# First attention of a two-layer macaron transformer: the row-score steps in another order

## What was changed

`ROW_STEPS` lists (query tile, 512-key chunk). The twelve pairs stay the same, their order becomes another.

```diff
         TILE_STEPS = [(qc, kt) for qc in range(2) for kt in range(4 * qc + 4)]
-        ROW_STEPS = [(qt, kc) for qt in range(QT) for kc in range(qt // 4 + 1)]
+        ROW_STEPS = [(3, 0), (2, 0), (1, 0), (0, 0), (7, 1), (6, 1), (5, 1), (4, 1), (4, 0), (5, 0), (6, 0), (7, 0)]
         T_GROUP = 2 * len(TILE_STEPS)
```

## The computation

```python
x = x + 0.5 * _L0_ffn_ref(_layernorm(x), ...)
x = x + _L0_attn_ref(_layernorm(x), Wq, Wk, Wv, Wo)      # this one
x = x + 0.5 * _L0_ffn_ref(_layernorm(x), ...)
x = x + 0.5 * _L1_ffn_ref(_layernorm(x), ...)
x = x + _L1_attn_ref(_layernorm(x), ...)
x = x + 0.5 * _L1_ffn_ref(_layernorm(x), ...)

# in _L0_attn_ref, after the rotary embedding of q and k
scores = jnp.einsum('bhqd,bhkd->bhqk', q, k) / math.sqrt(hd)
scores = scores + causal[None, None]
probs = jax.nn.softmax(scores, axis=-1)
ctx = jnp.einsum('bhqk,bhkd->bhqd', probs, v)
```

## Where the time went without the edit

| | before |
|---|---|
| three runs, us | 2889.46, 2859.10, 2820.82 |
| median, us | 2859.1 |
| profiled execution, us | 2821.34 |
| its span, us | 2819.5 |
| mean granted TensorE clock | 0.952 |
| TensorE busy over the span | 2564.2 us (91%) |
| VectorE busy | 1877.1 us (67%) |
| ScalarE busy | 1368.4 us (49%) |
| row-score reductions (line 1282), 384 | 195.8 us, mean 552 ns, 66.0 us idle before them |
| exponents (line 1249), 192 | 154.6 us, mean 811 ns, 121.2 us idle before them |

### Its profile

How to read it: one execution, slowest core, us unless ns; L and a number is a source line. 1 busy time by engine, 2 the same in 40 slices (tenths; PEclk the granted TensorE clock), 3 DMA queues, 4 the chain that set the end, 5 groups by cost and what they waited for, 6 DMA issues and landing times. The chain is left out here.

```text
span 2819.5 us, 51077 instructions
## 1 busy us (share of the span) xinstructions
PE 2564.2 (91%) x17384; PEld 2138.3 (76%) x17384; DVE 1877.1 (67%) x3962; ACT 1368.4 (49%) x2422; POOL 547.6 (19%) x365
## 2 busy tenths in 40 slices
PE   3985999959899999996999999999999599999999
PEld 3963555448788888885788877878878588888888
DVE  4566786366677776764666767767777667767773
ACT  3421565634454444453555555555555344544453
POOL 1000000030333442412010010010000414424420
PEclk9986897879999999997999999999999799999999
DMA  4035242010000000000000000000000100000000
GB/s 152 0 85 133 36 56 28 2 60 0 30 1 30 30 15 15 0 1 19 20 20 1 19 19 0 19 19 0 19 30 1 60 0 30 1 30 30 0 0 30
DMA packets 18956, 73.51 MB, mean 26 GB/s; under 512 B 3328, under 2 KB 8192, under 8 KB 15616
## 3 DMA queue, kind: packets, MB, share of 16 engines
q1 hardware_dynamic: 18816, 71.78, 8.9%
HBM read 61.02 MB, written 10.49 MB: 25 GB/s over the span
## 5 line engine op out<-in xcount | busy, mean ns | idle before, releaser
L316 PEld LDWEIGHTS ps<-w,hid 128*128 128x128 f32 x5376 | 698.7, 191 | 65.8 <-DVE rb L386 22.8
L316 PE MATMUL ps<-w,hid 128*128 128x256 f32 x5376 | 720.5, 284 | 9.4 <-DVE rb L386 6.2
L291 PE MATMUL ps<-xT,w 128*128 (+1 forms) x2688 | 707.7, 399 | 0.0
L460 DVE TENSOR_TENSOR hid<-gel,hid 128x512 fp32r<-128x512 f32 x448 | 438.9, 990 | 365.8 <-ACT hid L357 355.7
L351 ACT ACTIVATE gel<-ps,b 128x512 f32<-128x512 f32 x448 | 307.4, 687 | 613.5 <-issue 594.1
L291 PEld LDWEIGHTS ps<-xT,w 128*128 128x128 f32 x2688 | 482.5, 191 | 79.6
L357 ACT ACTIVATE hid<-gel 128x512 fp32r<-128x512 f32 x448 | 272.7, 621 | 0.0
L740 PE MATMUL ps<-pT,v_sb 128*128 128x512 f32 (+3 forms) x1152 | 261.4, 357 | 3.4 <-DVE pT L843 3.4
L713 PE MATMUL ps<-k_sb,q_sb 128*128 128x512 f32 (+3 forms) x1152 | 251.4, 351 | 1.5 <-DVE q_sb L860 1.4
L832 DVE TENSOR_REDUCE negmax<-ps 128x1 f32<-128x128 f32 (+7 forms) x256 | 191.7, 751 | 72.8 <-PE ps L716 71.7
L1282 DVE TENSOR_REDUCE nmx<-ps 128x1 f32<-128x512 f32 (+3 forms) x384 | 195.8, 552 | 66.0 <-PE ps L1149 38.4
(11 more groups left out here) (111 smaller groups left out, 3111.0 us busy)
## 6 DMA issues: line engine op xcount, KB each, us to landing
wraw<-in_wffn SPq DMA_DIRECT2D x11, 2048.0 KB, 7.6
xb<-in_w_a SPq DMA_DIRECT2D x8, 1280.0 KB, 5.5
qk_dram<-rope_hl SPq DMA_DIRECT2D x16, 512.0 KB, 3.0
xT<-qk_dram SPq DMA_DIRECT2D x60, 128.0 KB, 8.1
xb<-in_wffn SPq DMA_DIRECT2D x3, 2048.0 KB, 12.1
qk_own<-qk_dram SPq DMA_DIRECT2D x36, 128.0 KB, 6.6
x<-in_x SPq DMA_DIRECT2D x4, 512.0 KB, 5.6
rot<-in_rot SPq DMA_DIRECT2D x1, 2048.0 KB, 18.7
```

The lines of the kernel that those rows point to most:

```text
L291: last = nc.tensor.matmul(ps[:, HPS + j % 4, :], w[par][:, wp, 0, k * HIDDEN + j * PART:k * HIDDEN + (j + 1) * PART], xT[:, xp, k, bass.ds ...
L316: last = nc.tensor.matmul(y_ps[:, t, :], hid[:, hp, j % 4, t * PART:(t + 1) * PART], w[par][:, wp, 1, j * DIM:(j + 1) * DIM], start=j == 0 ...
L460: nc.vector.tensor_tensor(hid[:, 1, j % 4, :], gel[:, j % 4, :], hid[:, 0, j % 4, :].bitcast(f32), ALU.subtract).then_inc(low_done, 1)
```

## Expected

The prediction took TensorE to bound the first attention, busy 96.82 us of 100. Column widths 0, late reductions +0.5 and short words -0.75 us in each of eight groups gave -2 us: 2859 - 2 = 2857 us, range 2818 to 2888.

## On the chip

Run time went up by 1.5%.

| | before | after |
|---|---|---|
| median of 10 runs, us | 2850.59 | 2895.54 |
| lowest and highest, us | 2820.82, 2897.98 | 2857.74, 2927.63 |
| profiled execution, us | 2821.34 | 2888.46 |
| mean granted TensorE clock, profiled execution | 0.952 | 0.924 |

The ratio after to before is 1.015, 95% interval 1.0078 to 1.0222: slower, by some 43 us. Ratios here leave out the executions that are over 1.5% above the fastest of their kernel; since most of this kernel's spread is its clock, the mean clock of all executions is given beside each ratio: 0.9215 after (12 executions), 0.940 before (32 executions in the sessions of the first six experiments; 0.941 in 19 of the last).

The account below looks back on a forecast made before the run.

Parts of the forecast that it names:

- on TensorE what the wide words lose the narrow ones win: 0: First attention: a group's columns stay the same, 0.24 us a word for 384 columns, so TensorE's net change is 0.
- the 0.5 and 0.75 us a group: First attention, eight groups: 0.5 us lost to late reductions, 0.75 us won in short words, together -2 us.
- the widest tile step with the narrow weighted sum gets no worse: First attention, widest tile step beside the narrow weighted sum: claimed no worse, with no cost put on it.
- The charge of 0.5 us a group for VectorE's limit in the wide run: Five wide row steps in a row: VectorE 13.7 us against TensorE 12.9 to 15.3 us, charged 0.5 us a group.
- the wide run: The five wide row steps that stand in a row after the change, listed 9th to 12th and then 1st.
- the 0.75 us a group won in the short words: Short words at each end of the ladder no longer wait for a 512-wide reduction: 0.75 us a group won.
- The strongest way to slower, 2883 us,: VectorE finishes 512-wide steps late, the maxima slip past their tile matmul: 3 us a group, 2883 us; no separate chance.
- The first half of that rival: In the slower case of 2883 us, the part claiming that VectorE finishes the 512-wide steps late.
- The bound of 8 us on what a better order can win: First attention: TensorE idle 3.2 us per 100 over some 250 us, so at most about 8 us to win.
- The range, 2818 to 2888 us,: Whole kernel: range around the forecast of 2857 us, mostly the spread of the runs before.
- The 0.96 given to a change within 2%: Whole kernel: chance 0.96 of within 2%, against 0.01 for faster and 0.03 for slower by over 2%.

Follow-up runs that it names:

- the first six experiments: Six variants of the old or new order, with reductions cut to 128 columns or row steps placed otherwise; medians from 2818.63 to 2892.55 us.
- the last: Two variants of the new order: reductions beside tile steps 0, 1, 4, 5 cut to 128 columns, 2829.74 us; old widths beside steps 1 and 5, 2851.15 us.
- all ten kernels: The old order (2850.59 us), the new order (2895.54 us) and eight variants of them with reductions cut or row steps placed otherwise (2818.63 to 2892.55 us).

## Review

### Why the prediction missed

**What happened.** The new order is slower by a ratio of 1.015 (1.0078 to 1.0222), median 2895.54 us against 2850.59 us, because TensorE's granted clock is low for more of the first attention. In the two profiled executions that stage takes 367 us at a mean clock of 0.67, against 302 us at 0.86, with the same instructions. The main cause is a wait of TensorE for VectorE, behind which the clock falls. It arises in tile steps 1 and 5, each of which has a light word: a tile matmul and a row score, but no weighted sum. With a wide row step there, TensorE runs out of work before VectorE's reductions free a bank. The new order put 512 columns in step 5, where 384 had stood, and the wait there grew from 0.41 to 0.61 us; both times that its trace passes the step at full clock, the clock falls. It also put 384 columns in step 1, where 128 had stood; there the wait is 0.39 us, no fall follows within 4 us in three passes at full clock, and a share of step 1 in the loss isn't shown.

**How far this is shown.** With the reductions beside tile steps 0, 1, 4 and 5 cut to 128 columns and all of TensorE's work as in the new order, the kernel took 2829.74 us at a mean clock of 0.947 (ratio to the old order 1.0007). So the new pairing of widths on TensorE doesn't cost the time by itself, without the waits. The edit cut four steps, not the two with light words alone. With the whole computation and the old widths, 128 and 384, in these two steps, while nine of the other ten row steps stood as in the new order, it took 2851.15 us (1.0030, 0.9982 to 1.0078) at 0.939. The other way round, the old order with 512 columns beside step 5 took 2870.63 us (1.0104, 1.0005 to 1.0203), and the new order with the 512 columns moved from step 5 to step 1 stayed slow, 2892.55 us (1.017). With the new order beside tile steps 8 to 11 alone nothing was lost (2850.28 us, 0.9999), with it beside steps 0 to 7 alone most was (2886.01 us, 1.0097). The wait doesn't bring a fall every time. Counted over the traces of all ten kernels, in passes that begin at full clock and have row scores beside them: with 512 columns in a light step (waits of 0.6 us) the clock fell within 4 us of the light word's start in 8 of 10, with 384 columns in step 5 (most waits 0.4 to 0.5 us) in 5 of 13, with reductions of 128 columns in step 5 in 1 of 9. Four of these 14 falls had another idle stretch of 1.1 to 2.2 us beside them. The clock carries the time: over 32 executions of the old order time falls by 2217 us for each unit of mean clock, and 2217 x (0.940 - 0.9215) = 41 us is nearly all of the 45 us between the medians. The Trainium skill, TensorE: Matmul & The Clock Gate, section "A second HAM failure mode: psum-queue depth-cycling", describes a kernel whose small idle times between groups of matmuls, as it cycles through PSUM banks, make the clock swing between its two levels. The traces here agree: the waits of 0.61 us in step 5 of the new order, and of 0.58 us in step 1 where the 512 columns stood there, are for a bank of the ring, and a fall follows both.

**The step that failed: "on TensorE what the wide words lose the narrow ones win: 0".** This priced every word at full clock. There it nearly holds: 18 words took 23.87 us against 23.43 us, and 0.44 us in each of eight groups would be 3.5 us (an estimate) of the 45. But the same group of 24 words takes 51.3 us at the low level and 32.2 us at the high one, so one word behind which the clock falls can cost more than all differences in columns; the 0.5 and 0.75 us a group over which the sum argued were the small terms. A second statement failed with it, that "the widest tile step with the narrow weighted sum gets no worse". It was put at nothing without a reason. That is tile step 5: its row step went from 384 to 512 columns, its wait from 0.41 to 0.61 us, and there the clock fell. What the profile of before had to say of it was there: a clock of 0.86 over the stage, full in most stretches and at half in others, and runs that spread from 2820.82 to 2889.46 us. The prediction took that spread for noise around an unchanged clock, when it was the sign of a clock that falls in some executions more often than in others.

**The charge of 0.5 us a group for VectorE's limit in the wide run, and the 0.75 us a group won in the short words.** The win isn't there: the 18 words at full clock hold all of the short words, and they took 0.44 us more, not less. The charge can't be checked whole, as tile steps 5 to 7 of the wide run lie outside these 18 words and no pass over all three stood at full clock; what the trace has of it is the wait in step 5, 0.2 us longer. Direct costs of this size don't make 45 us. The total idle time of VectorE and TensorE doesn't tell; where in the group the wait falls does.

**The strongest way to slower, 2883 us,** had VectorE finish the wide steps late, so that the maxima land behind the tile matmul that needs them, at 3 us a group. It was right in direction and came near the time by luck, for its price rests on a reason that the trace rules out: the maxima did not slip. Tile matmuls waited for their DMA 6.3 us in the new trace and 6.5 us in the old. The first half of that rival, VectorE late in a wide step, was the cause, but through the clock, which the rival doesn't have.

**The bound of 8 us on what a better order can win** (3.2 us of idle TensorE in 100) counted idle time and not what the clock gives back. With the waits for VectorE taken out of the old order by short reductions everywhere, which leaves out part of each maximum, it took 2818.63 us, a ratio of 0.9887 (0.9820 to 0.9953, four executions), 31 us by the medians. Whether an order alone can win more than 8 us no run shows.

**The range, 2818 to 2888 us,** missed the median by 7.5 us. It had been taken from the spread of the old kernel's runs, and the change moved the whole spread: 2857.74 to 2927.63 us. The 0.96 given to a change within 2% held, at 1.5%, though not for the reason given.

**What stays open.** Once low, the clock of the new kernel stayed low from 374 to 486 us with TensorE busy nearly all the time. It came back almost only in tile steps 6 and 7, where wide tiles, wide row scores and whole weighted sums stand together, and passed that place twice without rising; why it rose on one pass and not on another no run shows. In the new order, cutting all reductions gave back less clock (0.936) than cutting those of four steps (0.947), which the light words don't explain. The traces also have single idle stretches of TensorE that nothing in the profile accounts for (1.7 and 3.6 us in the new kernel's, 3.0 us in that of the four steps' reductions cut, 1.4, 2.3 and 2.2 us in that of the old order with short reductions), each with a fall of the clock in it or right behind it. Both orders have them, so they aren't proper to the new one; whether the order has a share in how many there are, no run asked.

### What to carry to other kernels

When TensorE bounds a stage and its granted clock moves between its levels within it, price a reordering by where TensorE's waits fall before counting instructions: find the words with the least TensorE work and keep the other engine's demand low there, even if the totals balance. Matching wide with wide and narrow with narrow looks even, but it took the slack from the lightest words. A spread of some per cent between runs of the old kernel, in step with the mean clock, is a sign that the clock falls easily; here a wait 0.2 us longer then cost far more than it lasted.

### What the runs showed of the hardware that was not expected

- A wait of 0.6 us was followed by a fall of the clock, while the old order's waits of 0.4 us in the same word mostly were not (one fall in five passes at full clock, against two in two in the new order's trace and three in four in that of the old order with 512 columns beside step 5; one of these five falls had an idle stretch of 1.67 us ahead of the wait too).
- A busy TensorE can stay at the low level: 29.87 us busy of 30 at a granted clock of 0.50, and some 112 us in a row without rising. The Trainium skill, TensorE: Matmul & The Clock Gate, section "Part 1: The HAM clock gate", gives sustained activity as what lifts the clock to 2.4 GHz. This stretch differs from it, and the measurement decides: a high busy share in the profile didn't lift the clock here.
- At the low level the stage is not twice as long: 51.3 us a group against 32.2 us, a ratio of 1.6. A pair of 512-column tile matmuls shows the same, 0.79 us against 0.50 us.
